# Gathers of the first expert stage held to TensorE's tiles, gathers back of two batches in pairs

## What was changed

Three things. A gather of tile k (from the fourth on) waits for the transpose of tile k - 3 instead of that of tile k - 8. The gathers back of token tiles 0 to 7 each wait for one more finished result tile (AFTER) and signal pairs (`pair_in`) instead of batches. VectorE takes the pairs after tiles 17, 19, 21 and 22 instead of 17, 18, 20 and 21, and waits at each for its own pair.

```diff
--- before.py
+++ after.py
@@ -24,7 +24,8 @@
 NV = NG * NE
 TPE = TOK // P
 UPTO = [(S * (g + 1) + NE * (P - 1)) // P for g in range(NG)]
-BACK = {17: (0, 1), 18: (2, 3), 20: (4, 5), 21: (6, 7)}
+BACK = {17: (0, 1), 19: (2, 3), 21: (4, 5), 22: (6, 7)}
+AFTER = {0: 14, 1: 15, 2: 16, 3: 17, 4: 18, 5: 19, 6: 20, 7: 21}
 
 
 PARTS = 2
@@ -37,6 +38,7 @@
 UNROLL = 8
 RING = 4
 FIRST = 3
+NEAR = 2
 LEAD = 4
 AHEAD = UNROLL + 2
 BY_ACT = 2
@@ -245,6 +247,7 @@
         y_stored = [sem(f"y_stored{g}") for g in range(NG)]
         w2_in = sem("w2_in")
         yb_in = [sem(f"yb_in{g}") for g in range(NG)]
+        pair_in = [sem(f"pair_in{n}") for n in range(len(BACK))]
         h1_ready = sem("h1_ready")
         h1_half_ready = sem("h1_half_ready")
         h1T_ps = sem("h1T_ps")
@@ -534,8 +537,8 @@
             def move_rows():
 
                 def gather(k):
-                    if k >= UNROLL:
-                        pool.wait_ge(xg_T, k - UNROLL + 1)
+                    if k >= FIRST:
+                        pool.wait_ge(xg_T, max(1, k - NEAR))
                     g.indirect_dma_start(out=Xg[:, k % UNROLL, :], out_offset=None, in_=xn_scr,
                                          in_offset=bass.IndirectOffsetOnAxis(ap=srcu[:, k:k + 1], axis=0)
                                          ).then_inc(g_in[k % UNROLL], 16)
@@ -557,9 +560,11 @@
                 here = slot_scr[0:UPTO[group] * P, :]
                 for j in part:
                     t = group * GT + j
+                    if t in AFTER:
+                        pool.wait_ge(y_ready, AFTER[t])
                     g.indirect_dma_start(out=Yg[:, t, :], out_offset=None, in_=here,
                                          in_offset=bass.IndirectOffsetOnAxis(ap=posu[:, t:t + 1], axis=0)
-                                         ).then_inc(yb_in[group], 16)
+                                         ).then_inc(pair_in[t // 2] if t in AFTER else yb_in[group], 16)
 
             def residuals(b):
 
@@ -1285,8 +1290,7 @@
             def take_back(tiles):
 
                 g = tiles[0] // GT
-                if tiles[0] % GT == 0:
-                    dve.wait_ge(yb_in[g], 16 * GT)
+                dve.wait_ge(pair_in[tiles[0] // 2], 16 * 2)
                 for t in tiles:
                     x_done = v.scalar_tensor_tensor(out=x[:, t, :], in0=Yg[:, t, :], scalar=gate[:, t:t + 1],
                                                     in1=x[:, t, :], op0=ALU.mult, op1=ALU.add)
```

## The program it belongs to

```python
def _L0_ffn_ref(x, router_W, router_b, W1, b1, W2, b2):
    logits = jnp.einsum('bsd,de->bse', x, router_W) + router_b
    probs = jax.nn.softmax(logits, axis=-1)
    top1 = jnp.argmax(probs, axis=-1)
    mask = jax.nn.one_hot(top1, N_EXPERTS, dtype=x.dtype)
    gates = mask * probs
    h = jax.nn.relu(jnp.einsum('bsd,edf->besf', x, W1) + b1[:, None, :])
    y = jnp.einsum('besf,efd->besd', h, W2) + b2[:, None, :]
    return jnp.einsum('bse,besd->bsd', gates, y)
...
x = x + 0.5 * _L0_ffn_ref(_layernorm(x), ...)      # first expert stage
x = x + _L0_attn_ref(_layernorm(x), ...)           # linear attention and feed-forward
x = x + 0.5 * _L0_ffn_ref(_layernorm(x), ...)      # second expert stage
```

## Where the time went without the edit

| what | value |
|---|---|
| median of 3 runs | 231.31 us (230.52 to 231.33) |
| the profiled execution, its own time | 229.51 us |
| its span in the trace | 227.8 us |
| busy: TensorE / VectorE / ScalarE / GpSimd | 84% / 56% / 50% / 54% |
| granted TensorE clock, 22 to 30 us | 0.97 (4.29 of 8.00 us busy) |
| granted TensorE clock, 30 to 40 us | 0.69 |
| granted TensorE clock, 40 to 90 us | 1.00 |
| DMA share 50 to 60 / 60 to 70 / 70 to 80 us | 0.83 / 0.65 / 0.22 |
| chain that ended last, by engine | PE 47%, DVE 14%, POOL 13%, DMA 8%, ACT 8% |

### Its profile

How to read it: one execution, slowest core, us unless ns; L and a number is a source line. 1 busy time by engine, 2 the same in 40 slices (tenths; PEclk the granted TensorE clock), 3 DMA queues, 4 the chain that set the end, 5 groups by cost and what they waited for, 6 DMA issues and landing times.

```text
span 227.8 us, 4552 instructions
## 1 busy us (share of the span) xinstructions
PE 192.5 (84%) x1415; PEld 159.5 (70%) x1415; DVE 128.5 (56%) x519; ACT 112.9 (50%) x321; POOL 123.7 (54%) x190
## 2 busy tenths in 40 slices
PE   5888669999999986777879997989874999999992
PEld 2754259999998755566645657579421999999981
DVE  4698511222226636576678976875532257777752
ACT  2720024666665568948867845231100566666660
POOL 7862477744765888294221940747870045555554
PEclk9999958999999999999999999999999799999999
DMA  6799497898762110499960000001118357596700
GB/s 177 211 381 341 136 352 253 281 299 274 273 217 71 58 39 23 158 414 413 411 254 0 3 1 0 25 25 41 50 50 269 139 196 246 185 302 218 259 24 0
DMA packets 29752, 40.26 MB, mean 177 GB/s; under 512 B 4229, under 2 KB 20392, under 8 KB 28704
## 3 DMA queue, kind: packets, MB, share of 16 engines
q1 hardware_dynamic: 23968, 33.58, 41.7%
q0 software_dynamic: 2496, 4.76, 7.5%
q10 hardware_dynamic: 3264, 1.62, 2.6%
HBM read 10.78 MB, written 14.46 MB: 111 GB/s over the span
## 4 chain that ended last, share of the span: by engine, by line
PE 47%; DVE 14%; POOL 13%; DMA 8%; ACT 8%; issue 7%; ACTq 1%; SPq 1%; DVEq 0%; POOLq 0%
PE bank L899 15%; PE bank L911 13%; PE bank L1035 5%; POOL xnT L560 4%; PE bank L1022 4%; DMA xnT<-slot_scratch,posu 3%; POOL rstd L500 3%; PE bank L892 2%; DMA rb<-in_L_ffn_router_b_dram 2%; DMA eqrq<-row_scratch 2%; DMA Xg<-xn_scratch,srcu 2%; PE bank L777 2%; DVE ysb L1405 2%; ACT h L704 1%; PE bank L803 1%
## 5 line engine op out<-in xcount | busy, mean ns | idle before, releaser
L635 ACT ACTIVATE hT<-bank,ewc_own 128x128 f32<-128x128 f32 x184 | 52.4, 368 | 66.3 <-PE bank L899 65.5
L899 PE MATMUL bank<-xT,ewc_own 128*128 128x128 f32 x368 | 51.8, 287 | 1.7 <-DVE xT L1239 1.7
L911 PE MATMUL bank<-ew,hT 128*128 x368 | 49.8, 279 | 1.3 <-ACT hT L635 1.3
L899 PEld LDWEIGHTS bank<-xT,ewc_own 128*128 128x128 f32 x368 | 47.7, 203 | 2.1 <-issue 2.1
L911 PEld LDWEIGHTS bank<-ew,hT 128*128 128x128 f32 x368 | 45.7, 195 | 1.9 <-issue 1.8
L583 POOL DMA_INDIRECT out_dram<-ysb,eqrq x23 | 22.5, 979 | 32.8 <-DVE ysb L1266 30.3
L539 POOL DMA_INDIRECT Xg<-xn_scratch,srcu x23 | 22.0, 957 | 14.9 <-PE bank L892 7.7
L777 PE MATMUL bank<-ones_bf 128*128 128x512 bf16 x84 | 22.9, 400 | 4.7 <-POOL ident L445 2.6
L1245 DVE TENSOR_TENSOR ysb<-bank,ewc_own 128x128 f32<-128x128 f32 x23 | 6.7, 290 | 29.2 <-PE bank L911 25.0
L575 POOL DMA_INDIRECT row_scratch<-pay,posu x16 | 15.8, 987 | 13.5 <-DVE posu L1210 10.4
L560 POOL DMA_INDIRECT xnT<-slot_scratch,posu x16 | 15.6, 976 | 5.4 <-issue 4.0
(11 more groups left out here) (213 smaller groups left out, 318.1 us busy)
## 6 DMA issues: line engine op xcount, KB each, us to landing
ewc_own<-ew SPq DMA_DIRECT2D x46, 322.0 KB, 3.5
row_scratch<-xn SPq DMA_DIRECT2D x8, 1024.0 KB, 10.5
ew<-in_L_ffn_W_dram SPq DMA_DIRECT2D x1, 2048.0 KB, 11.8
ew<-in_L_ffn_W_dram SPq DMA_DIRECT2D x8, 256.0 KB, 8.0
slot_scratch<-ysb SPq DMA_DIRECT2D x23, 64.0 KB
eqrq<-row_scratch SPq DMA_DIRECT2D x15, 70.0 KB, 2.7
x<-in_L_attn_x_dram SPq DMA_DIRECT2D x4, 256.0 KB, 4.3
xn_scratch<-xn ACTq DMA_DIRECT2D x4, 256.0 KB, 6.8
```

Of the source, the lines that this page charges most:

```text
L635: last = A(hT[:, t.slot, c * P:(c + 1) * P], bank[2 + t.parity][:, c * P:(c + 1) * P], ACT.Relu, bias=ewc[t.ahead][:, B1_AT + c:B1_AT + c ...
L899: last = mm(bank[2 + t.parity][:, c * P:(c + 1) * P], ewc[t.ahead][:, c * P:(c + 1) * P], xT[:, t.slot, :], start=True, stop=True)
L911: last = mm(bank[4 + t.parity][:, 0:D], hT[:, t.slot, c * P:(c + 1) * P], ew[:, bass.ds(e[k], 1), W2_AT + c * D:W2_AT + (c + 1) * D].squee ...
```

## Timing with the edit

The kernel now needs 4.4% more time.

The changed kernel took 240.06 us (median of 10 runs, 238.44 to 240.87) beside 229.80 us for the kernel before on the same chips (10 runs, 228.51 to 231.33). The ratio is 1.0436, with a 95% interval of 1.0393 to 1.0480: 10.0 us slower (0.0436 x 229.8). The profiled executions differ by less, 8.5 us: 237.99 against 229.51 us, with spans of 236.2 and 227.8 us. The trace of the changed kernel is that of its fastest execution, and it reached tile 19's transpose 1.44 us earlier than the trace before, so positions behind that are also given from this transpose.

A forecast was written before the change was run, and what follows sets the result against it. It took TensorE to limit the first expert stage at about 1.9 us a tile, and GpSimd's in-order stream to take over behind it. Its sum was 231.3 + 8.5 + 0.7 = 240.5 us, between 237.3 and 243.2.

The forecast's parts named there:

- the mechanism: GpSimd's in-order stream: the last gather follows tile 19's transpose instead of tile 14's, and all eight gathers back stand behind it.
- loss of 9.2 us: Whole kernel: 8.5 us for the later normaliser of batch 0 plus 0.7 us for a possible low clock.
- the gathers back 9.5 us later: GpSimd's stream: last gather 9.5 us later, so the first gather back moves from 60.67 to about 70.1 us.
- almost 5: VectorE after tile 17's result: stands almost 5 us for the pair of tiles 0 and 1, landing near 74.0.
- about 4.6: TensorE in the first expert stage: stands about 4.6 us because copies of xT wait behind VectorE's pair.
- 81.4: Normaliser of batch 0: starts near 81.4 us instead of 72.88, after token tile 7's gather waits for tile 20.
- Nothing behind has slack: After the normaliser of batch 0: its whole delay of 8.5 us reaches the kernel's end.
- The low clock behind the gap: TensorE's gap: if the clock falls there, about 2 us come on top; 0.7 was added.
- 8.5 for the normaliser: Normaliser of batch 0: starts 8.5 us later, carried whole into the sum.
- 0.7 for the clock: TensorE's gap: 0.7 us added for a clock fall that would cost about 2 us.
- No late transpose waited for a gather: Late transposes on TensorE: none waits for a gather, so removing DMA bursts ahead of it was given nothing.

## Looking back

### Why the prediction was right

The prediction named the mechanism and its places, and its loss of 9.2 us was close to the 10.0 us measured (interval 9.0 to 11.0). That the time itself came within half a microsecond, 240.5 us (range 237.3 to 243.2) against 240.06, was in part luck, as told below.

**The cause of the loss.** GpSimd issues everything in one stream: 23 gathers of rows for the tiles, a memset, eight gathers back, then the normaliser of batch 0. Holding each row gather to the transpose three tiles before its own moves the last of them from behind tile 14's transpose to behind tile 19's, and with it all that stands behind it. The first gather back went from 6.00 us ahead of tile 19's transpose to 3.47 us behind it. With that hold taken out and all the rest of the change kept the kernel took 231.8 us, 1.2% above the kernel before instead of 4.4%; with the hold alone it took 238.7 us, 4.05% above. The prediction had the gathers back 9.5 us later; it was 9.47 us against the tiles.

This is a wait on an issuing engine, not on a queue. The Trainium skill says so in "DMA: Bandwidth & Descriptors", section "Anatomy of one DMA — SWDGE (gpsimd) path": "any semaphore wait happens on the issuing sequencer before dispatch". The trace agrees: GpSimd issued the last row gather only at 65.78 us, after tile 19's transpose, and the memset and the first gather back, which need nothing of tile 19, came behind it at 66.72 and 68.70.

**Two ways from there to the end.** First, VectorE: it wanted the first pair of gathers back after tile 17 and stood 4.79 us (the prediction: almost 5), which kept the copy of xT from TensorE for 4.60 us (the prediction: about 4.6). Second, GpSimd itself: the normaliser of batch 0 started at 81.06 us instead of 72.88 (the prediction: 81.4). The close match of 81.06 and 81.4 is luck: this trace had reached tile 19's transpose 1.44 us earlier than the one before, and from that transpose the normaliser stands at 15.83 us where the prediction had 14.7 and the kernel before 6.21. The runs weigh the two ways. With the pairs taken back only after tiles 20 to 22, TensorE's gap in the expert stage went, and the kernel was still 2.9% slower than before: eight gathers back, 1.25 us apart, and a normaliser behind them fill that time by themselves. Shortening GpSimd's list alone, by dropping the waits for finished tiles, gave nothing that could be measured (4.37% against 4.36%), since the statistics came late from the other way. Put side by side: in the two kernels without the gap the time rose with GpSimd's way, by 2.7 us where the normaliser came 3.16 us later against the tiles (gathers free again) and by 6.7 us where it came 7.02 us later (pairs taken back later). In the three with it the time rose by 9.3 to 10.0 us, though the normaliser came 7.02, 8.09 and 9.62 us later. So GpSimd's way alone makes two thirds of the loss; once TensorE stands, the time no longer follows the normaliser, and the costs of the two ways don't simply add. TensorE's way without GpSimd's delay was not run.

**Nothing behind has slack.** The prediction carried the whole delay to the end of the kernel. This held: in the traces the chain is 7.9 us later at ScalarE's first piece for batch 3 (108.16 against 100.23 us), after a rise of 8.2 us at the normaliser of batch 0. It was read from GpSimd's stream, which runs from that normaliser to the last gathers back with hardly a gap.

**What was mis-sized.** The low clock behind the gap was put at about 2 us if it came, and entered the sum at 0.7. It came: the granted clock was 0.66 in 73 to 78 us. Read from the chain, the three projections after the gap took 1.67, 1.71 and 1.06 us, where 0.89 is the usual piece: 1.77 us in all. Together the two terms (8.5 for the normaliser and 0.7 for the clock) made 9.2 us; against the tiles the normaliser rose by 9.62 us with the low clock in it. The sum is a little low against the measured 10.0 us, but inside its interval of 9.0 to 11.0. The predicted time came closer than the loss because it started from 231.31 us, the median of the first three runs, where the kernel before has 229.8 us over ten: a start 1.5 us too high stood against a loss 0.8 us too low. The Trainium skill's page "TensorE: Matmul & The Clock Gate", section "What's actually happening", names two levels of the clock, 1.2 and 2.4 GHz. The trace agrees: the granted clock stood at 0.50 in 75 to 77 us and at 1.00 in 78 to 79, and a projection took 1.71 us at the one and 0.89 at the other.

**What the hold was worth.** No late transpose waited for a gather before or after, so there was nothing to win there; only the first two waited, 3.5 us before and 3.2 after. The median from issue to landing of these gathers fell from 4.3 to 3.7 us, which no late transpose noticed. The rest of the change isn't free either: with the hold out it costs 1.2%, as token tile 7's gather stood for tile 20's result and the normaliser was 3.16 us later against the tiles. The later take-backs, which weren't tried alone, didn't set that place in this trace: the statistics they deliver were complete 0.7 us before that gather was issued. With the hold in place the same rest adds only 0.3% (4.36% against 4.05%), which is within the intervals.

### What to carry to other kernels

Before pacing an engine's transfers to a consumer, read what else stands behind them in that engine's stream: the last paced item moves by the whole change of the pace (here five tiles of 1.9 us), and everything that stands close behind it moves too. A wait that moves late in one stream reaches a second engine that expected its result at a fixed place in its own stream, so price both ways to the end, and don't expect a repair of either one alone to give back more than the other leaves. Where no consumer waits for a transfer, as here, holding it back has little to win and what stands behind it to lose.

### What the runs showed of the hardware

TensorE's clock fell and rose again at different times early in the first expert stage, and not by kernel. In the kernel before, the granted clock was 0.50 from 30 us on, 0.85 in 36 to 37 and 1.00 from 37; in the changed one it was 0.50 from 30, 0.83 in 33 to 34 and 1.00 from 34; with the gathers free again it was 1.00 from 33. The fourth tile's transpose (tile 3) started at 36.34 us before and at 34.90 after the change, at 34.32 with the gathers free again, 35.50 with the hold alone, 36.91 with the later pairs and 36.77 without the waits for finished tiles. The two kernels without the hold lie 2.0 us apart, and the four with it spread over nearly the same range, so the hold doesn't explain the order; what does isn't shown. This spread of 2.6 us between traces is as large as some of the effects looked for, so positions had to be counted from a tile and not from the start of the span.

TensorE came back from its gap of 4.60 us (69.3 to 73.9 us) with the granted clock still at 1.00, and it fell only then. The changed kernel's windows (columns: window, length, busy us of PE, PEld, DVE, ACT, POOL, clock, DMA share, GB/s):

```profile
73.00:74.00 1.00, 0.10 (x1) 0.13 (x2) 0.97 (x6) 0.00 (x0) 0.69 (x2) 1.00 0.14 41
74.00:75.00 1.00, 1.00 (x7) 1.00 (x8) 0.15 (x1) 0.00 (x0) 0.70 (x2) 0.66 0.39 115
75.00:76.00 1.00, 1.00 (x6) 1.00 (x6) 0.00 (x0) 0.39 (x2) 0.89 (x1) 0.50 0.31 82
```

Without the waits for finished tiles the gap was as long (4.60 us), but the clock stood at 0.50 in 74 to 75 us, before TensorE came back at 75.77, and the first projection took 2.05 us instead of 1.67. With the hold alone (gap of 7.09 us) it stood at 0.50 from 73 us on, and the chain shows 2.05, 1.71, 1.71 and 1.05 us for the four projections that followed. So the same gap had a different price in two traces, and the longer one the highest.
